# An attention-weighted GRU on one core: the product of attention weight and update gate moves to POOL in the last stage

## What was changed

In the phase REST POOL multiplies z_t by the attention weights (mult) into az_t and signals az_ok; VectorE no longer computes that product there, and waits for az_ok as it did before. In the phases before REST the product stays on VectorE. The gathers of the sparse features move from behind POOL's loop into its body for SOFT_4, the phase directly ahead of REST, for which POOL has no other work.

```diff
+            multf = mult[:, :, :].rearrange("p k d -> p (k d)")
+
+            def shares(phase, body):
+
+                base = pool.snap(body * UN)
+                flip = held(pool, "flip", (body & 1) * (UN * P), 0, UN * P)
+                pool.wait_ge(s_bc[3], since(pool, plan, phase, body, 3) * 64)
+                for u in range(UN):
+                    pool.wait_ge(z_ok, base + (u + 1))
+                    nc.gpsimd.tensor_tensor(az_t[:, :], z_t[:, :],
+                                            multf[:, bass.ds(limited(flip + u * P, 0, (2 * UN - 1) * P), P)],
+                                            ALU.mult).then_inc(az_ok, 1)
+
             def one(phase, body, nxt=None):
+                if phase is REST:
+                    shares(phase, body)
+                    return
+                if phase is SOFT_4:
+                    for c in range(2):
+                        for f in range(NSP):
+                            gather(sparse[:, c, f * E:(f + 1) * E], misc_idx[:, c, 2 + f:3 + f]).then_inc(s_sparse, 16)
                 seq = sequence(phase, body)
                 if not seq:
                     return
...
             run(pool, plan, one)
-            for c in range(2):
-                for f in range(NSP):
-                    gather(sparse[:, c, f * E:(f + 1) * E], misc_idx[:, c, 2 + f:3 + f]).then_inc(s_sparse, 16)
...
                     if phase.aug:
                         a1 = begun + (u + 1)
                         share = az_t[:, :]
-                        v.tensor_tensor(share, z_t[:, :], multf[:, bass.ds(limited(flip + u * P, 0, (2 * UN - 1) * P), P)],
-                                        ALU.mult).then_inc(az_ok, 1)
+                        if phase is not REST:
+                            v.tensor_tensor(share, z_t[:, :],
+                                            multf[:, bass.ds(limited(flip + u * P, 0, (2 * UN - 1) * P), P)],
+                                            ALU.mult).then_inc(az_ok, 1)
                         dve.wait_ge(az_ok, a1)
```

## What the kernel has to compute

```python
def step(h, inp):
    g, av, v = inp
    gh = h @ whh.T + bhh
    i_r, i_z, i_n = jnp.split(g, 3, axis=-1)
    h_r, h_z, h_n = jnp.split(gh, 3, axis=-1)
    r = jax.nn.sigmoid(i_r + h_r)
    z = av * jax.nn.sigmoid(i_z + h_z)
    n = jnp.tanh(i_n + r * h_n)
    h_new = (1.0 - z) * h + z * n
    return (jnp.where(v, h_new, h), None)
```

## The kernel as it stood

| | |
|---|---|
| time, median of 3 runs | 1148.72 us |
| time of the profiled execution | 1141.1 us |
| its span in the trace | 1139.4 us |
| mean granted clock of TensorE | 0.969 |
| busy over the span: PE, DVE, ACT, POOL | 84%, 66%, 47%, 48% |
| the stretch of the last phase, 897 to 1127 us: PE, DVE, ACT, POOL busy | 182.43, 153.63, 91.95, 0.00 us |
| chain that ended last, over the span: PE, DVE, ACT | 66%, 14%, 9% |

### Its profile

One profiled execution on the slowest core, in us unless ns is written; L12 is line 12 of the kernel. 1 busy time (PEld: TensorE's weight loads), 2 busy tenths in 40 slices (PEclk: granted clock), 3 DMA queues, 4 the chain that ended last, 5 costly groups with the idle time before them and its releaser, 6 DMA issues.

```text
span 1139.4 us, 24751 instructions
## 1 busy us (share of the span) xinstructions
PE 959.3 (84%) x6245; PEld 834.1 (73%) x6245; DVE 756.1 (66%) x2916; ACT 534.9 (47%) x1689; POOL 543.4 (48%) x683
## 2 busy tenths in 40 slices
PE   4688888888888888888898897888798887888886
PEld 2588888888888888886777776777688755555554
DVE  7566666666666565667777777777666466666665
ACT  8255454454544454545454555455544243443442
POOL 4676676767666665736777647565550000000000
PEclk8799999999999999999999999999989699999998
DMA  4111111111111111111111111221160101001010
GB/s 123 15 30 24 24 25 24 25 24 30 25 27 24 25 24 24 25 22 30 31 26 31 29 26 28 37 42 30 30 41 20 26 19 37 18 20 35 18 37 0
DMA packets 103326, 32.84 MB, mean 29 GB/s; under 512 B 92979, under 2 KB 102644, under 8 KB 103284
## 3 DMA queue, kind: packets, MB, share of 16 engines
q1 hardware_dynamic: 86004, 23.49, 10.0%
q0 software_dynamic: 17280, 8.88, 6.3%
HBM read 21.10 MB, written 0.73 MB: 19 GB/s over the span
## 4 chain that ended last, share of the span: by engine, by line
PE 66%; DVE 14%; ACT 9%; issue 7%; POOL 2%; DMA 1%; DVEq 1%; POOLq 0%; SPq 0%; ACTq 0%
PE bank_r L644 18%; PE bank_z L638 7%; PE bank_n L644 7%; PE bank_z L644 6%; PE bank L684 5%; ACT z_t L947 4%; PE bank_r L638 4%; PE bank L657 4%; PE bank_n L638 4%; PE bank L658 4%; PE bank L664 4%; DVE m_t L1162 3%; ACT r_t L942 3%; DVE az_t L1175 2%; DVE keep_t L1179 2%
## 5 line engine op out<-in xcount | busy, mean ns | idle before, releaser
L491 POOL DMA_INDIRECT fetched<-emb,stage_idx x520 | 495.8, 953 | 154.2 <-issue 143.2
L942 ACT ACTIVATE r_t<-bank_r,bias_col 128x64 f32<-128x64 f32 (+1 forms) x432 | 144.4, 338 | 409.7 <-PE bank_r L644 409.5
L1162 DVE SCALAR_TENSOR_TENSOR m_t<-bank_n,bias_col,r_t 128x64 f32<-128x64 f32 (+1 forms) x432 | 134.6, 315 | 271.3 <-ACT r_t L942 249.2
L644 PE MATMUL bank_r<-keep_t,minus_r 128*128 128x64 f32 (+1 forms) x864 | 169.8, 282 | 59.3 <-DVE keep_t L1179 30.3
L644 PEld LDWEIGHTS bank_r<-keep_t,minus_r 128*128 128x128 f32 x864 | 135.3, 194 | 113.9 <-DVE keep_t L1179 80.0
L638 PE MATMUL bank_z<-ring,gw 128*128 (+1 forms) x434 | 126.6, 377 | 90.9 <-ACT z_t L947 90.9
L644 PE MATMUL bank_n<-state,gw 128*128 128x64 f32 (+1 forms) x864 | 178.0, 292 | 0.0
L947 ACT ACTIVATE z_t<-bank_z,bias_col 128x64 f32<-128x64 f32 (+1 forms) x432 | 144.4, 338 | 63.2 <-PE bank_z L644 35.2
L644 PE MATMUL bank_r<-v_t,gw 128*128 128x64 f32 (+1 forms) x864 | 170.1, 282 | 0.0
L644 PE MATMUL bank_z<-state,gw 128*128 128x64 f32 (+1 forms) x864 | 167.6, 280 | 0.0
L638 PEld LDWEIGHTS bank_z<-ring,gw 128*128 128x128 f32 x434 | 64.8, 190 | 124.9 <-ACT z_t L947 124.9
(11 more groups left out here) (156 smaller groups left out, 1249.0 us busy)
## 6 DMA issues: line engine op xcount, KB each, us to landing
ring<-state SPq DMA_DIRECT2D x160, 64.0 KB
mult<-att_dram SPq DMA_DIRECT2D x72, 128.0 KB, 3.1
fetched<-emb,stage_idx POOLq DMA_INDIRECT x520, 2.3
gw<-gate_w SPq DMA_DIRECT2D x1, 768.0 KB, 5.5
aw<-att_w SPq DMA_DIRECT2D x2, 256.0 KB, 3.7
att_dram<-ring SPq DMA_DIRECT2D x4, 128.0 KB, 2.3
ring<-ints SPq DMA_DIRECT2D x1, 411.0 KB, 3.9
gw<-gate_w SPq DMA_DIRECT2D x2, 192.0 KB, 5.5
```

The costliest lines, as they stand in the source:

```text
L491: return nc.gpsimd.indirect_dma_start(out=dst, out_offset=None, in_=emb[:, :], in_offset=bass.IndirectOffsetOnAxis(ap=idx, axis=0))
L644: last = mm(to[:, lo:lo + width], w_of(mode), h[:, at:at + width], start=False, stop=True, skip_group_check=True)
L942: last = A(r_t[:, at:at + width], bank_r[q][:, lo + at:lo + at + width], ACT.Sigmoid, bias=bias(mode, R_))
L1162: last = v.scalar_tensor_tensor(m_t[:, at:at + width], bank_n[q][:, hn + at:hn + at + width], bias(mode, HN_), r_t[:, at:at + width], ALU. ...
```

## On the chip

Slower: a run takes 1.1% more time than it did.

The changed kernel took 1160.56 us (median of 12 runs, 1155.83 to 1176.33) against 1147.62 us for the kernel before beside it (median of 12 runs, 1142.23 to 1155.22). The ratio is 1.0113, 95% interval 1.0079 to 1.0147: some 13 us slower.

The account below looks back on a forecast made before the run. The prediction took the last stage as a closed loop of single instructions, no engine full: 0.42 + 0.18 = 0.60 us over POOL against 0.47, 0.13 us later in 88 steps, 11 us slower; 1159 us, range 1146 to 1171.

Parts of the forecast that it names:

- what counts is the way from z_t to keep_t: Last stage, each step: 0.47 us from z_t's end to keep_t's start is set against the way over POOL, 0.60 us.
- POOL's product takes 0.42 us: POOL's multiplication in each last-stage step: 0.29 to 0.42 us expected, the upper part taken.
- The bound from a POOL operation with one input tile: POOL's only 128x128 operation, with one tensor read, took 0.29 us; taken as the product's lower end.
- the slope of the iotas for the second input: POOL's iotas grow by 0.26 us per 256 columns, so a second input of 128 columns adds 0.13 us.
- The two handovers: ScalarE to POOL and POOL to VectorE in each last-stage step: 0.08 to 0.32 us for both, 0.18 taken.
- Nothing makes the delay up, and 88 equal steps pay it: Last stage: v_t follows keep_t on VectorE, so 0.13 us later in each of 88 steps makes 11 us slower.
- The sparse gathers bring nothing: The gathers keep their place in POOL's queue, ahead of the last stage, and bring no gain.
- The way to the other side: POOL needs only 0.29 us and both handovers 0.04 us: keep_t starts 0.10 us earlier, 88 times, giving 1140 us.

## Review

### Why the prediction was right

The main cause: in each of the 88 steps of the last phase, keep_t has to wait for the weighted gate, and the way of that product over POOL, from the end of the update gate z_t to the start of keep_t, takes 0.66 us where VectorE took 0.47. Each step inside a body went from 2.47 to 2.65 us, the last phase from 220.40 to 233.24 us, and the kernel from 1147.62 to 1160.56 us, ratio 1.0113 (1.0079 to 1.0147). Three runs show that the delay of keep_t is enough, and that neither POOL's work as such nor the moved gathers cost time: with only a second, useless product put between az_t and keep_t on VectorE, and POOL idle, keep_t came 0.20 us later and the step was 0.20 us longer (1163.99 us, ratio 1.0181); with POOL multiplying two constant tiles for the same 0.45 us in each step while VectorE idles, the kernel took 1143.82 us, ratio 0.9977; with the gathers moved alone it took 1145.3 us, ratio 0.9989.

- *The product is taken off VectorE but keep_t still waits for it, so what counts is the way from z_t to keep_t.* Right. VectorE's work in the phase fell by 17 us, and it then waited 35.0 us for POOL.
- *POOL's product takes 0.42 us, with 0.29 us as the lower bound.* Near: it took 0.453 us, against 0.285 us on VectorE, 1.6 times as long. The bound from a POOL operation with one input tile was far too low, and the slope of the iotas for the second input a little low. The Trainium skill, page "GPSIMD Engine Reference", section "3.1 Elementwise — side-by-side cycle accounting", gives some 2.6 cycles per element for an elementwise operation on two tensors on POOL against 1 on VectorE, and 1.96 times VectorE's time for an add of 2048 columns. The trace agrees in direction, with 1.6 times for a product of 128 columns.
- *The two handovers take 0.18 us together.* They took 0.21: 0.17 us from ScalarE to POOL, in which the trace shows a register operation of 0.05 us for the tile's address and 0.07 us of issue, and 0.04 us from POOL to VectorE. The way was foretold as 0.60 us and is 0.66, so a step lost 0.19 us and not 0.13.
- *Nothing makes the delay up, and 88 equal steps pay it.* This term was wrong, and hid the error of the one above. Inside a body it holds. At the start of a body, TensorE and VectorE began late before (TensorE's first product 0.33 us after keep_t's end in place of 0.06, m_t 0.09 us after r_t's end in place of 0.03), and those steps took 2.79 us. Now the chain of the step runs through TensorE, z_t, POOL and keep_t, without m_t; TensorE's late start has shrunk to 0.11 us, and these steps take 2.65 us like the others: 10 x 0.13 = 1.3 us given back. The 77 other distances grew by 14.3 us in all, and 14.3 - 1.3 gives 13 us, where 88 x 0.13 gave 11. With 0.19 us in all 88 steps it would have been 17 us: the two errors run against each other, so that the sum lies nearer than its terms, which is luck.
- *The sparse gathers bring nothing.* Right: moved alone, a ratio of 0.9989 (0.996 to 1.0018).
- *The way to the other side, a short handover and a short product, at 1140 us.* It did not come. With the product left out of the phase altogether the kernel took 1136.2 us, ratio 0.9905: v_t then waits for tanh, and a step falls by only 0.11 us. So some 9 us (the steps of the phase, 217.91 to 209.26 us) to 11 us (the medians) is all that a faster product can win there.

A rival that the prediction did not have, that POOL and VectorE disturb each other, shows in one run but not in this change. When POOL and VectorE both computed the product, side by side, keep_t grew from 0.29 to 0.43 us and the kernel took 1163.37 us, ratio 1.0145. The Trainium skill, page "SBUF — State Buffer", section "Who interferes with whom", says that a VectorE instruction with two SBUF inputs contends with a GpSimd instruction that reads SBUF, and that one with at most one SBUF input, outside the two-port modes, does not. The trace agrees on the first, with 0.43 us for keep_t there. On the second it says little: in the changed kernel bank_n, one of whose inputs lies in PSUM, kept its 356 ns, but only its last 0.08 us runs beside POOL.

### What to carry to other kernels

In a loop of dependent steps, cost a move to another engine from the producer's end to the consumer's start: handover, the instruction on the new engine, handover, against the same stretch before; what the old engine is relieved of counts only if the consumer starts earlier. Then look for the second course through the loop: it bounds what a perfect move can win (here 0.11 us per step of the 0.32 us between az_t's start and keep_t's), and it can take costs off the path that were on it. A test that adds the same work on another engine beside the old one can bring in an overlap that the change itself does not have; put the added work into idle time, and put the delay in without the engine.

### What the hardware showed that was not expected

- With a product on POOL beside two VectorE instructions that read two SBUF tiles each, POOL's grew from 0.45 to 0.58 us and the second of VectorE's, keep_t, from 0.29 to 0.43 us; the first, az_t, which began 0.02 us ahead of POOL, kept its 0.28 us. A product of two other tiles in VectorE's idle time took 0.45 us.
- POOL started 0.17 us after ScalarE's end when it first had to form an address from a register, and 0.08 us after VectorE's end (1042.40 to 1042.48) when its operands had fixed addresses and the trace has no register operation; TensorE starts 0.05 us after the same z_t (1061.34 to 1061.39). That the register operation makes the difference is likely from its place in the chain, but the sender differs too, and it was not tried alone.
- The change made the steps even: 2.79 us at the start of a body and 2.47 us inside it became 2.65 us for all.
